# A graph network kernel: destination scores laid out in step order, and the feature table made ahead of the step data

## The chip, the cores and the metric

One core of one Trainium2 chip. The metric is the device time of one execution in microseconds (us); times before are the median, lowest and highest of three runs. A core has five engines that run side by side and are ordered by semaphores alone: PE (TensorE, matrix products into eight PSUM banks of 2 KB per partition), DVE (VectorE), ACT (ScalarE), POOL (GpSimd, which here issues the gathers) and SP (SyncE, which issues the other DMAs).

## The reference, cut to what matters

A graph with 1875 nodes and 60,000 edges, sorted by destination, goes through four layers; behind each stands a residual and a layer norm. The change touches the preparation of layer 0, a relational attention layer with 8 edge types and 4 heads:

```
feat_all = einsum('ni,rhid->rnhd', x, conv_weights)       # 8 relations, 4 heads, 64 each
el = sum(feat_all[type, src] * attn_l[type], -1)
er = sum(feat_all[type, dst] * attn_r[type], -1)
e  = leaky_relu(el + er, 0.2)
alpha = softmax of e over the edges of one destination
h  = segment_sum(alpha * feat_all[type, src], dst) + bias
x  = layernorm(x + h)
```

Layers 1 (message network with gates), 2 (two mean aggregations) and 3 (attention over heads) follow; layers 1 and 2 use a matrix that counts the edges between each pair of nodes.

## The kernel before

**Steps.** The 60,000 edges lie in 469 tiles of 128. A window is 16 destinations (`WINS` = 118 of them). A step is one pair of a tile and a window that meet: `STEPS` = 468 + 118 = 586 at most, in order. The kernel finds on the chip which window (`WS`) and which tile each step has; `IOT - WS` is the tile. `SEL` and `SEL16` are one-hot matrices of step against tile, by which PE picks for every step its tile's source numbers, destinations and keys.

**Feature table.** PE makes `feat_all` for 15 node tiles in 4 column blocks: 60 products of two inner halves (L1546), float32, each half in two passes in the trace. ACT copies each block out of PSUM (L578), appends the source scores (L568), SP stores it to `feat_table` in memory (L410), over 8 buffers. Scores of all nodes against both attention vectors come from `score_tables` (L1479), whose input `VL` DVE makes from `W0` and the two attention rows `AT` (L913, L914). The destination scores go to `er_table` (L402).

The dictionary `between` puts the other PE work into that loop, by the index ahead of which it stands: score tables at 10, `last_destinations` at 16, `windows_begun` at 19, the three `step_field` calls at 22, 24 and 27 (L1502), `step_keys` at 30, 32, 34, 36, 38 (L1519), `row_places` at 42 (L1529). DVE does its part of each (L950 to L989) while the table goes on.

**Gathers.** When all 60 blocks are stored (`row_dma[k]` at `fs_all[k]`), POOL gathers for every edge the row of 260 floats that belongs to its source and type: one indirect DMA for each of the 469 tiles (L547). The tiles come in parts of 4 and 3, the parts go round six places (`NPL`), that is 21 tiles. A place is free again when SP has stored the part to `edge_rows` (L418) and ACT has taken its scores by `collect` (L586). ACT runs its `collect` calls at fixed places of its program: from group 1 on, 5 for every 4 groups of the window stage, 38 in all; 5 behind it; the others spread over the count stage.

**Window stage** (L1575 to L1591 on PE). For each of 32 groups of 4 lanes (`NG`, `PG`) PE broadcasts the keys of all steps (`broadcast_keys`), DVE and ACT turn them into one-hot matrices `KO` in a ring of three (`compare`, L1041 to L1045; ACT L605, L607), and `er_group` multiplies each 128 steps' one-hots by 12 columns of `ERW`: 4 heads in three bf16 parts that sum to the float32 score. Which 12 columns, is read from the table `OFFP` into registers: a step's window times 12. `ERW` is `er_table` split by DVE (L1031 to L1035). DVE sums the parts (`sum_parts`, L1050). Of the 32 groups the first 19 (`GTAIL`) have 20 products, the others 16. ACT also zeroes part of the count matrix in each group. Behind it PE transposes and places the sums (L1605, L1616).

**Count stage** (L1626 on PE, L1084, L1085 and L1091 on DVE, L629 on ACT): 586 steps, each one product and one addition into the count matrix.

Of the kernel before, what the change touches and what calls it, by code (L numbers as in the profile page):

```python
# [23 lines left out]
BF16 = mybir.dt.bfloat16  # L24
# [10 lines left out]
P = 128  # L35
# [3 lines left out]
H = 4  # L39
# [128 lines left out]
def build(nc, rec, x, xT, edge0, w0, a0l, a0r, cols, hrow, wrel, brow, wih, w1, w2, w3, b3, wp1, bp1, wl1, bl1, wr1, wp2, bp2, wl2, bl2, wr2,  # L168
          wt3, a3l, a3r, out):
    ctx = ExitStack()  # L170
    with ctx:
# [103 lines left out]
        OFFP = EARLY[:, 45 * Q + 8:45 * Q + 8 + P * SC].bitcast(I32)  # L275
        ERF = EARLY[:, 48 * Q:48 * Q + WINS * H].rearrange("p (w h) -> p w h", h=H)
        ERG = EARLY[:, 49 * Q:49 * Q + WINS * H].rearrange("p (w h) -> p w h", h=H)
# [10 lines left out]
        ERW = AR[:, A_ERW:A_ERS].bitcast(BF16)  # L288
        ERWv = ERW.rearrange("p (w q h) -> p w q h", q=3, h=H)
# [20 lines left out]
        def chunk(at, k, wide):  # L310
# [37 lines left out]
            key_ev er_st er_ld erw_ready kc_ev oht er_mm er_red et_mm et_ev selt sc_mm flag_cmp flag_mm  # L348
# [30 lines left out]
        def _(sp):  # L379
# [6 lines left out]
            sp.dma_start(W0, w0.rearrange("(k p) n -> p k n", k=2)).then_inc(s["ld_w0"], 16)  # L386
            sp.dma_start(AT[:, 0, :], a0l.broadcast_to([P, R8 * D])).then_inc(s["ld_at"], 16)
            sp.dma_start(AT[:, 1, :], a0r.broadcast_to([P, R8 * D])).then_inc(s["ld_at"], 16)
            sp.dma_start(XT0, xT.rearrange("(k p) n -> p k n", k=2)).then_inc(s["ld_xt"], 16)
# [99 lines left out]
        def _(pool):  # L489
# [42 lines left out]
            pool.dma_start(ERF, er_t[0:NW * R8, :].rearrange("(w c) h -> c w h", c=P)).then_inc(s["er_ld"], 16)  # L532
# [6 lines left out]
            pool.wait_ge(s["sel_free"], 1)  # L539
            for m in range(NPB):  # L540
                k = m % NPL
                if m >= NPL:
                    pool.wait_ge(row_dma[k], fs_all[k] + 16 * (m // NPL))
                    pool.wait_ge(s["collected"], m - NPL + 1)
# [17 lines left out]
        def _(act):  # L562
# [26 lines left out]
            Z0 = 44 * Q  # L589
# [204 lines left out]
        def _(dve):  # L794
# [143 lines left out]
            link(v.memset(OFFP, 0))  # L938
            for c in range(SC):
                n = min(P, STEPS - P * c)  # L940
                v.tensor_scalar(OFFP.rearrange("p (a c) -> p a c", c=SC)[:, 0:n, c], WS[:, P * c:P * c + n], float(3 * H), None, ALU.mult)
# [5 lines left out]
            v.tensor_copy(FL16.rearrange("p f n -> p (f n)"), Fl[:, 0:3, :].rearrange("p f n -> p (f n)")).then_inc(s["sel_ready"], 1)  # L947

# [26 lines left out]
            for c in range(SC):  # L975
                link(v.tensor_scalar(SCOL[:, c:c + 1], pcol[:, 0:1], float(P * c), float(P), ALU.add, ALU.mult))
            for c in range(SC):
                n = min(P, STEPS - P * c)
                dve.wait_ge(s["key_mm"], c + 1)
# [931 lines left out]
```

## Time and profile before

| | us |
|---|---|
| median of 3 runs (lowest to highest) | 1828.06 (1821.54 to 1829.03) |
| span of the profiled execution | 1946.7 |
| own time of the profiled execution, beside the span | none is given |
| feature table and its insertions on PE | 22 to 154 |
| window stage | 164 to 404, and 404 to 428 behind it |
| count stage | 428 to 935 |
| softmax over destinations | 935 to 1016 |
| weighted rows scattered to nodes | 1016 to 1246 |
| layers 1, 2 and 3 | 1246 to 1947 |

In the profile busy time is the time in which an engine works; idle time in front of an instruction is put down to what released it. "issue" is idle time that ends with nothing that the profile shows. In a timeline a row is start, length, engine, line, operation, output and inputs, how many are merged, and in brackets the idle time before. "PEclk" or the clock is the share of full speed that PE was granted: 1.00 is 2.4 GHz, 0.50 is 1.2 GHz.

### The profile page before, as it was taken

How to read it: one execution, taken by the hardware profiler on the slowest of the kernel's cores; microseconds unless marked ns; L12 is line 12 of the kernel's file. 1: busy time of each engine (PE TensorE's matmuls, PEld its weight loads, DVE VectorE, ACT ScalarE, POOL GpSimd, SP SyncE). 2: the span in 40 equal slices, each digit the busy share in tenths (PEclk: the TensorE clock that was granted, in tenths of full speed). 3: DMA queues.
4: the chain of work that ended last, by engine and by line, in shares of the span. 5: the costliest groups of instructions: out<-in, count | busy, mean ns of one | idle time of the engine just before them, and what ended most of it. 6: DMA issues, size and time to landing. Idle time of an engine off the chain costs nothing.

```text
span 1946.7 us, 22362 instructions
## 1 busy us (share of the span) xinstructions
PE 1461.8 (75%) x5398; PEld 733.7 (38%) x5398; DVE 1153.3 (59%) x3024; ACT 786.8 (40%) x1243; POOL 531.3 (27%) x517
## 2 busy tenths in 40 slices
PE   5894765577666766666359999798999889989930
PEld 3342433231111111111237777554445444644620
DVE  5412432239888988898999999852181460450636
ACT  1331332237666766676200000035774527327121
POOL 0105555556757666775000000000000000000023
PEclk9996555575555555555559999899999989999975
DMA  3535455554545455554129888300000010000022
GB/s 149 166 141 170 143 164 166 173 162 142 177 150 177 150 166 170 173 172 151 44 84 307 270 271 269 96 1 24 1 1 1 0 33 1 1 11 1 1 61 63
DMA packets 84509, 223.94 MB, mean 115 GB/s; under 512 B 18456, under 2 KB 27588, under 8 KB 83908
## 3 DMA queue, kind: packets, MB, share of 16 engines
q1 hardware_dynamic: 60452, 158.01, 23.4%
q0 software_dynamic: 23968, 64.77, 12.6%
q8 instruction: 53, 0.87, 0.2%
q14 instruction: 36, 0.29, 0.0%
HBM read 140.09 MB, written 82.63 MB: 114 GB/s over the span
## 4 chain that ended last, share of the span: by engine, by line
PE 38%; DVE 15%; issue 6%; DVEq 2%; ACT 1%; DMA 1%; POOL 0%; another core or an unknown queue 0%; SPq 0%; POOLq 0%
PE bank L1750 15%; PE bank L1687 11%; PE bank L1770 2%; DVE arena L1126 2%; DVE arena L1084 2%; PE bank L1734 2%; DVE adjacency L1091 2%; PE bank L1709 1%; DVE arena L1085 1%; PE bank L1839 1%; PE bank L1836 1%; PE bank L1816 1%; DVE arena L1276 1%; DVE arena L1274 1%; DVE arena L1172 1%
## 5 line engine op out<-in xcount | busy, mean ns | idle before, releaser
L547 POOL DMA_INDIRECT arena<-feat_table,arena x469 | 494.5, 1054 | 365.6 <-issue 231.4
L1626 PE MATMUL bank<-arena 128*128 128x480 f16 x586 | 337.2, 577 | 165.9 <-DVE arena L1085 96.7
L629 ACT ACTIVATE arena<-bank 128x480 uint16<-128x480 f32 x586 | 332.6, 572 | 164.4 <-PE bank L1626 109.4
L1750 PE MATMUL bank<-arena 128*128 128x472 f16 x1440 | 291.4, 366 | 10.5 <-DVE arena L1276 6.5
L555 POOL DMA_INDIRECT arena<-al_table,edge_ends x15 | 14.3, 956 | 964.7 <-DMA al_table<-arena 960.4
L1091 DVE TENSOR_TENSOR adjacency<-adjacency,arena 128x480 uint16 x586 | 234.3, 400 | 38.8 <-issue 22.8
L1687 PE MATMUL bank<-arena 128*128 x966 | 229.5, 392 | 0.8 <-issue 0.3
L1626 PEld LDWEIGHTS bank<-arena 128*128 128x128 f16 x586 | 60.9, 104 | 442.4 <-issue 219.9
L1750 PEld LDWEIGHTS bank<-arena 128*128 128x128 bf16 x1440 | 141.8, 99 | 160.2 <-issue 12.4
L1085 DVE TENSOR_SCALAR arena<-iota,arena 128x480 f16<-128x480 f16 x586 | 199.0, 340 | 0.0
L1687 PEld LDWEIGHTS bank<-arena 128*128 128x128 f32 x966 | 174.0, 190 | 56.6 <-issue 35.3
L1182 DVE TENSOR_TENSOR arena<-arena 128x1024 f32<-128x1024 f32 x118 | 140.3, 1213 | 16.9 <-DMA arena<-edge_rows 15.2
L1084 DVE TENSOR_SCALAR arena<-iota,arena 128x128 f16<-128x128 f16 x586 | 145.4, 248 | 4.1 <-ACT adjacency L593 4.1
L722 ACT ACTIVATE arena<-adjacency 128x1888 f16<-128x1888 uint16 x30 | 108.8, 3633 | 45.9 <-PE bank L1750 45.9
L703 ACT ACTIVATE arena<-adjacency 128x1888 f16<-128x1888 uint16 x30 | 109.0, 3636 | 33.7 <-PE bank L1750 33.7
L1589 PE MATMUL bank<-arena 128*128 x588 | 75.9, 187 | 53.3 <-issue 47.7
L1546 PE MATMUL bank<-arena 128*128 128x512 f32 x240 | 111.4, 620 | 5.9 <-ACT arena L578 3.0
L605 ACT ACTIVATE arena<-bank 128x512 f16<-128x512 f32 x64 | 35.3, 597 | 173.6 <-remote 81.1
L1575 PE MATMUL bank<-adjacency,ident 128*128 128x512 f16 x128 | 67.4, 617 | 47.1 <-DVE arena L1041 35.5
L661 ACT ACT_TABLE_LOAD x2 | 2.6, 1283 | 239.8 <-DVE ln_mean_var L1228 239.8
L1297 DVE COPY arena<-bank 128x472 f32<-128x472 f32 x12 | 7.0, 642 | 143.4 <-PE bank L1750 143.3
L1589 PEld LDWEIGHTS bank<-arena 128*128 128x128 f16 x588 | 58.6, 105 | 86.4 <-issue 74.7
(289 smaller groups left out, 1544.6 us busy)
## 6 DMA issues: line engine op xcount, KB each, us to landing
arena<-edge_rows SPq DMA_DIRECT2D x117, 520.0 KB, 4.7
edge_rows<-arena SPq DMA_DIRECT2D x67, 520.0 KB
edge_rows<-arena SPq DMA_DIRECT2D x67, 390.0 KB
feat_table<-arena SPq DMA_DIRECT2D x60, 260.0 KB, 2.1
arena<-feat_table,arena POOLq DMA_INDIRECT x469
arena<-in_w SPq DMA_DIRECT2D x1, 2048.0 KB, 10.1
arena<-in_xT SPq DMA_DIRECT2D x1, 1920.0 KB, 18.3
arena<-in_x SPq DMA_DIRECT2D x1, 1792.0 KB
```

What stands on the lines that cost most here:

```text
L547: g.indirect_dma_start(out=PLACE[k][:, t - lo, :], out_offset=None, in_=feat_t, in_offset=bass.IndirectOffsetOnAxis(ap=IE[:, t:t + 1], axi ...
L629: a.activation(EV[st % AS].rearrange("p r k -> p (r k)"), PS[4 + st % 4][:, 0:R2 * KW], ACT.Copy)\
L703: a.activation(chunk(CH1, c % 2, wide), ADJ[:, r, :].rearrange("p (n s) -> p n s", s=SH)[:, :, sh], ACT.Copy).then_inc(s["chunk_ready"], 1)
L1084: v.tensor_scalar(OHS[st % AS], iota128[:, :], lo, None, ALU.is_equal)
L1085: v.tensor_scalar(OHK[st % AS], iota480[:, :], key, None, ALU.is_equal).then_inc(s["a_oh"], 1)
L1091: v.tensor_tensor(dst, dst, EV[st % AS], ALU.add).then_inc(s["a_add"], 1)
L1182: v.tensor_tensor(rows, rows, al, ALU.mult).then_inc(s["r_wgt"], 1)
L1546: ins = mm(PS[c][:, :], XT0[:, k, P * t:P * (t + 1)], W0[:, k, 512 * c:512 * (c + 1)], start=(k == 0), stop=(k == 1))
L1589: ins = mm(PS[4 + g % 2][:, 3 * H * k:3 * H * (k + 1)], KO[g % 3][:, lo:lo + P], ERW[:, bass.ds(offs[k], 3 * H)], start=True, stop=True)
L1626: mm(PS[4 + st % 4][:, 0:R2 * KW], OHS[st % AS], OHK[st % AS], start=True, stop=True).then_inc(s["a_mm"], 1)
L1687: mm(BANKS[:, bass.ds(out_at, D)], OHR[:, (st // RG) % ORING, P * (st % RG):P * (st % RG + 1)], FBf[:, bass.ds(places[st % RK] >> 12, D)], ...
L1750: ins = mm(PS[4 * fo + j][:, 0:CW], m[:, P * fo:P * (fo + 1)], ch[:, CW * j:CW * (j + 1)], start=(c == 0 and q == 0), stop=(c == n - 1 and ...
```

## The change

Three things change together.

1. PE picks, for every step and once, the destination scores of the step's window: `step_scores` multiplies the scores (118 windows on the partitions, `ERH`) by the one-hot matrix of window against step (`SELW`), in float32, for 4 heads, into banks 4 to 7; DVE splits the result into three bf16 parts (`split_step_scores`) in `ERQ`, seen as `ERK` by product. `er_group` then reads its 12 columns at a place fixed in the program: column `P * c + PG * g + j` of each of 12 rows. `OFFP`, its DVE work, the register loads and `ERW` go. The read of `er_table` has the windows on the partitions.
2. `step_keys`, `step_field` and `row_places` leave the `between` dictionary and stand behind the table, with the keys first, and `step_scores` last. DVE evacuates the keys before the fields. Banks are handed on by waits that are new: `step_field` 1 on all keys, `step_scores` on `sel_free` and the keys, the first broadcast on `flag_ready` 2. The first four parts of the gathers no longer wait for `sel_free`; the third slot waits for `key_mm`.
3. SP loads `XT0` right behind `W0` and ahead of the two attention rows.

ACT zeroes 36 instead of 44 blocks of 512 columns during the window stage and the rest behind it.

```diff
-        OFFP = EARLY[:, 45 * Q + 8:45 * Q + 8 + P * SC].bitcast(I32)
-        ERF = EARLY[:, 48 * Q:48 * Q + WINS * H].rearrange("p (w h) -> p w h", h=H)
-        ERG = EARLY[:, 49 * Q:49 * Q + WINS * H].rearrange("p (w h) -> p w h", h=H)
+        ERT = EARLY[0:WINS, 48 * Q:49 * Q]
+        ERH = EARLY[0:WINS, 49 * Q:50 * Q].rearrange("p (h c) -> p h c", h=H)
+        SELW = EARLY[:, 4 * Q:4 * Q + STEPS]
+        ERR = EARLY[:, 8 * Q:8 * Q + H * STRIDE].rearrange("p (h s) -> p h s", h=H)
+        ERS3 = EARLY[:, 36 * Q:36 * Q + 3 * H * STRIDE // 2].bitcast(BF16)
+        ERQ, ERK = ERS3.rearrange("p (q h s) -> p q h s", q=3, h=H), ERS3.rearrange("p (k s) -> p k s", k=3 * H)
...
-        ERW = AR[:, A_ERW:A_ERS].bitcast(BF16)
-        ERWv = ERW.rearrange("p (w q h) -> p w q h", q=3, h=H)
...
             sp.dma_start(W0, w0.rearrange("(k p) n -> p k n", k=2)).then_inc(s["ld_w0"], 16)
+            sp.dma_start(XT0, xT.rearrange("(k p) n -> p k n", k=2)).then_inc(s["ld_xt"], 16)
             sp.dma_start(AT[:, 0, :], a0l.broadcast_to([P, R8 * D])).then_inc(s["ld_at"], 16)
             sp.dma_start(AT[:, 1, :], a0r.broadcast_to([P, R8 * D])).then_inc(s["ld_at"], 16)
-            sp.dma_start(XT0, xT.rearrange("(k p) n -> p k n", k=2)).then_inc(s["ld_xt"], 16)
...
-            pool.dma_start(ERF, er_t[0:NW * R8, :].rearrange("(w c) h -> c w h", c=P)).then_inc(s["er_ld"], 16)
+            pool.dma_start(ERT, er_t[0:NW * R8, :].rearrange("(w c) h -> w (c h)", c=P)).then_inc(s["er_ld"], 16)
...
-            pool.wait_ge(s["sel_free"], 1)
             for m in range(NPB):
                 k = m % NPL
+                if m == 2 * (NSLOT - 1):
+                    pool.wait_ge(s["key_mm"], SC)
...
-            Z0 = 44 * Q
+            Z0 = 36 * Q
...
-            link(v.memset(OFFP, 0))
-            for c in range(SC):
-                n = min(P, STEPS - P * c)
-                v.tensor_scalar(OFFP.rearrange("p (a c) -> p a c", c=SC)[:, 0:n, c], WS[:, P * c:P * c + n], float(3 * H), None, ALU.mult)
+            v.tensor_scalar(SELW, WS, pcol[:, 0:1], None, ALU.is_equal)
...
+            v.memset(ERQ[:, :, :, STEPS:STRIDE], 0.0)
+            dve.wait_ge(s["er_ld"], 16)
+            v.tensor_copy(ERH, ERT.rearrange("p (c h) -> p h c", h=H)).then_inc(s["ers_in"], 1)
+            for c in range(SC):
+                link(v.tensor_scalar(SCOL[:, c:c + 1], pcol[:, 0:1], float(P * c), float(P), ALU.add, ALU.mult))
+            for c in range(SC):
+                n = min(P, STEPS - P * c)
+                dve.wait_ge(s["key_mm"], c + 1)
+                v.tensor_scalar(TCOL[0:n, c:c + 1], PS[6 + c % 2][0:n, P:P + 1], 1.0 / P, None, ALU.mult)
+                if n < P:
+                    v.memset(KEY16[:, c, :], -1.0)
+                    link(v.memset(TMP[:, 0:1], 0.0))
+                v.tensor_scalar(KEY16[0:n, c, :], PS[6 + c % 2][0:n, 0:P], SCOL[0:n, c:c + 1], None, ALU.subtract)\
+                 .then_inc(s["key_ev"], 1)
...
-            for c in range(SC):
...
-            dve.wait_ge(s["key_mm"], SC)
...
+            def split_step_scores(n, lo, hi, src):
+                dve.wait_ge(s["ers_mm"], n)
+                hi_, mid, low = (ERQ[:, q, :, lo:hi] for q in range(3))
+                rest = ERR[:, :, lo:hi]
+                link(v.tensor_copy(hi_, src))
+                v.tensor_tensor(rest, src, hi_, ALU.subtract).then_inc(s["ers_ev"], 1)
+                dve.wait_ge(s["ers_ev"], n)
+                link(v.tensor_copy(mid, rest))
+                return v.tensor_tensor(low, rest, mid, ALU.subtract)
+            split_step_scores(1, 0, 512, BANKS[:, 4 * 512:8 * 512].rearrange("p (h s) -> p h s", h=H))
+            split_step_scores(2, 512, STEPS, PS[7][:, 0:H * (STEPS - 512)].rearrange("p (h s) -> p h s", h=H)).then_inc(s["erw_ready"], 1)
...
-            dve.wait_ge(s["er_ld"], 16)
...
-            link(v.tensor_copy(ERWv[:, :, 0, :], ERF))
-            link(v.tensor_tensor(ERG, ERF, ERWv[:, :, 0, :], ALU.subtract))
-            link(v.tensor_copy(ERWv[:, :, 1, :], ERG))
-            link(v.tensor_tensor(ERF, ERG, ERWv[:, :, 1, :], ALU.subtract))
-            v.tensor_copy(ERWv[:, :, 2, :], ERF).then_inc(s["erw_ready"], 1)
...
             def step_field(n, f):
-                if n == 0:
-                    pe.wait_ge(s["sel_ready"], 1)
+                if n == 1:
+                    pe.wait_ge(s["key_ev"], SC)
                 if n >= 2:
                     pe.wait_ge(s["fld_ev"], n - 1)
                 select(lambda g: FL16[:, f, P * g:P * (g + 1)], 4 + 2 * (n % 2)).then_inc(s["fld_mm"], 1)
             def step_keys(c):
-                pe.wait_ge(s["fld_ev"], 2)
+                if c == 0:
+                    pe.wait_ge(s["sel_ready"], 1)
...
-            between = {TABS_AT: score_tables, 16: last_destinations, 19: windows_begun, 22: lambda: step_field(0, 0),
-                       24: lambda: step_field(1, 2), 27: lambda: step_field(2, 1)}
-            between[42] = row_places
-            between.update({30 + 2 * c: (lambda c=c: step_keys(c)) for c in range(SC)})
+            between = {TABS_AT: score_tables, 16: last_destinations, 19: windows_begun}
+            def step_scores(n):
+                if n == 0:
+                    pe.wait_ge(s["ers_in"], 1)
+                    pe.wait_ge(s["sel_free"], 1)
+                    pe.wait_ge(s["key_ev"], SC)
+                    for h in range(H):
+                        ins = mm(PS[4 + h][:, 0:512], ERH[:, h, :], SELW[0:WINS, 0:512], start=True, stop=True)
+                else:
+                    pe.wait_ge(s["ers_ev"], 1)
+                    for h in range(H):
+                        ins = mm(PS[7][:, (STEPS - 512) * h:(STEPS - 512) * (h + 1)], ERH[:, h, :], SELW[0:WINS, 512:STEPS], start=True, stop=True)
+                ins.then_inc(s["ers_mm"], 1)
...
+                step_keys(c)
+            for n, f in enumerate((0, 2, 1)):
+                step_field(n, f)
+            row_places()
+            for n in range(2):
+                step_scores(n)
...
+            pe.wait_ge(s["flag_ready"], 2)
...
-                offs = offsets(PE, PG * SC * g, PG * SC, 3 * H * (WINS - 1), OFFP)
...
-                                 ERW[:, bass.ds(offs[k], 3 * H)], start=True, stop=True)
+                                 ERK[:, :, P * c + PG * g + j], start=True, stop=True)
```

## Rows read from the trace of the kernel before

**Rows 1.** The page, its first line.
```profile
span 1946.7 us, 22362 instructions
```

**Rows 2.** Windows: length; busy of PE, PEld, DVE, ACT, POOL; clock; DMA.
```profile
158.00:164.00 6.00, 0.88 (x3) 0.64 (x4) 4.59 (x10) 0.00 (x0) 4.78 (x5) 0.50 0.29 77
...
164.00:404.00 240.00, 141.66 (x792) 80.30 (x790) 74.69 (x130) 69.45 (x153) 142.10 (x150) 0.51 0.53 167
...
404.00:428.00 24.00, 20.62 (x54) 10.63 (x55) 4.23 (x10) 8.43 (x14) 13.60 (x14) 0.81 0.50 151
...
428.00:935.00 507.00, 341.10 (x600) 63.59 (x599) 442.08 (x1772) 341.94 (x677) 333.86 (x301) 0.51 0.51 160
...
1016.00:1246.00 230.00, 229.21 (x965) 173.47 (x964) 205.86 (x182) 0.00 (x0) 0.00 (x0) 0.99 0.82 266
```

**Rows 3.** Groups by line in 164:404 (count, busy, mean ns, idle, releasers).
```profile
L547 POOL DMA_INDIRECT arena<-feat_table,arena x150 | 142.8, 952 | 98.0 <-ACT arena L586 56.5 <-issue 41.5
```

**Rows 4.** The same view in 428:935.
```profile
L547 POOL DMA_INDIRECT arena<-feat_table,arena x301 | 333.9, 1109 | 157.3 <-issue 86.4 <-ACT arena L586 70.9
```

**Rows 5.** Timeline of PE in 196:212.
```profile
198.56 0.58 PE L1575 MATMUL bank<-adjacency,ident 128*128 128x512 f16 x1
...
202.78 0.58 PE L1575 MATMUL bank<-adjacency,ident 128*128 128x512 f16 x1
...
209.14 0.24 PE L1589 MATMUL bank<-arena 128*128 x3 [1.19 <-issue]
```

**Rows 6.** What the gaps of L1589 in 163:404 ended with (us, times).
```profile
  issue: 122.4, 149
```

**Rows 7.** Loads of registers (L362) by what they read, min/median/max ns.
```profile
L362 PEldq TENSOR_LOAD <-adjacency x32: 1227/1365/2531, 166.7 to 398.0; - x32
```

**Rows 8.** Timeline of PE in 20:165.
```profile
21.96 20.02 PE L1546 MATMUL bank<-arena 128*128 128x512 f32 x40 [2.95 <-DMA arena<-in_xT]
...
79.99 1.17 PE L1502 MATMUL bank<-adjacency 128*128 128x512 f16 x8 [3.05 <-DVE adjacency L947]
...
81.00 3.67 PE L1546 MATMUL bank<-arena 128*128 128x512 f32 x8
...
96.96 1.06 PE L1519 MATMUL bank<-adjacency,arena 128*128 128x129 f32 x8
...
97.85 3.60 PE L1546 MATMUL bank<-arena 128*128 128x512 f32 x8
...
122.84 31.06 PE L1546 MATMUL bank<-arena 128*128 128x512 f32 x72
...
163.71 0.58 PE L1575 MATMUL bank<-adjacency,ident 128*128 128x512 f16 x1 [2.96 <-issue]
```

**Rows 9.** Timeline of DVE in 19:162.
```profile
19.66 2.28 DVE L913 TENSOR_TENSOR adjacency<-arena,adjacency 128x2048 f32<-128x2048 f32 x1
...
86.57 0.47 DVE L958 TENSOR_SCALAR adjacency<-arena 128x586 f32<-128x586 f32 x1
...
96.30 0.66 DVE L973 SCALAR_TENSOR_TENSOR arena<-adjacency 128x483 int32<-128x483 int32 x1
...
123.70 0.68 DVE L993 TENSOR_TENSOR arena<-arena 128x508 f32<-128x508 f32 x1
...
154.82 0.68 DVE L1003 COPY adjacency<-bank 4x512 f32<-4x512 f32 x1 [28.52 <-PE bank L1554]
...
160.88 0.16 DVE L1030 CAST unsorted_flag<-bank 128x1 int32<-128x1 f32 x1 [0.77 <-PE bank L1557]
```

**Rows 10.** Timeline of POOL in 157:200.
```profile
157.83 1.01 POOL L547 DMA_INDIRECT arena<-feat_table,arena  x1 [98.88 <-issue]
...
196.31 0.94 POOL L547 DMA_INDIRECT arena<-feat_table,arena  x1 [6.79 <-ACT arena L586]
```

**Rows 11.** Timeline of ACT in 160:430.
```profile
169.82 0.25 ACT L586 ACTIVATE arena<-arena 128x16 f32<-128x16 f32 x1
...
426.97 1.16 ACT L593 ACTIVATE adjacency<-ones 128x1160 f32<-128x1160 f32 x1
```

More of the change, by code:

```diff
@@ L347, in build @@
             p_mm p_ev hi_ready cnt_red cnt_mm big_mm o_mm o_ready nrm_done h_ready pool_gate vl3_done t_mm t_ev t_st key_mm
-            key_ev er_st er_ld erw_ready kc_ev oht er_mm er_red et_mm et_ev selt sc_mm flag_cmp flag_mm
+            key_ev er_st er_ld ers_in ers_mm ers_ev erw_ready kc_ev oht er_mm er_red et_mm et_ev selt sc_mm flag_cmp flag_mm
             flag_ready srt_oh srt_hist srt_add srt_pre srt_a srt_b srt_c srt_d srt_e srt_put srt_link
@@ L973, in _ @@
             v.scalar_tensor_tensor(RTAB, IDI, float(FW * PACK), WSR, ALU.mult, ALU.add).then_inc(s["steps_done"], 1)
-            for c in range(SC):
[L976 to L979, printed above, removed]
-                v.tensor_scalar(TCOL[0:n, c:c + 1], PS[6 + c % 2][0:n, P:P + 1], 1.0 / P, None, ALU.mult)
-                if n < P:
-                    v.memset(KEY16[:, c, :], -1.0)
-                    link(v.memset(TMP[:, 0:1], 0.0))
-                v.tensor_scalar(KEY16[0:n, c, :], PS[6 + c % 2][0:n, 0:P], SCOL[0:n, c:c + 1], None, ALU.subtract)\
-                 .then_inc(s["key_ev"], 1)
-            dve.wait_ge(s["key_mm"], SC)
             dve.wait_ge(s["djr_mm"], 1)
             v.scalar_tensor_tensor(DJR, WSR, -float(P) / D, PS[4][:, 0:RSTEPS], ALU.mult, ALU.add).then_inc(s["sel_free"], 1)
+            def split_step_scores(n, lo, hi, src):
[9 more added lines that the diff above has]
+            split_step_scores(2, 512, STEPS, PS[7][:, 0:H * (STEPS - 512)].rearrange("p (h s) -> p h s", h=H)).then_inc(s["erw_ready"], 1)
             same, sameb = (FL[:, j, :].rearrange("p (g e) -> p g e", g=GR) for j in range(2))
@@ L1548, in _ @@
                 ins.then_inc(s["feat_mm"], 1)
+            for c in range(SC):
+                step_keys(c)
[4 more added lines that the diff above has]
+                step_scores(n)
             pe.wait_ge(s["flags_in"], 1)
```

## Prediction

> **What bounds the kernel now.** I read the page first (the length of the span), then windows of the kernel's stages, then groups by line inside two of them, then the timelines of PE, POOL, DVE and ACT around the edited code. The reader should see four things.
>
> The profiled execution spans 1946.7 us [rows 1]; it has no other time of its own. The timed runs have a median of 1828.06 us (1821.54 to 1829.03), so the profile is 118.6 us longer. A measurement of this kernel tells a change of about 0.5%, 9.1 us, from none.
>
> The window stage (32 groups of L1575 to L1591, with `compare` and `sum_parts` on DVE) fills 164 to 404 us, and there no engine is full: PE 142 of 240 us busy, DVE 75, ACT 69, POOL 142. The scatter stage 1016 to 1246 is 229 of 230 us of PE and holds no slack [rows 2].
>
> All that time POOL issues gathers. One takes 0.952 us plus the 0.3 us of issue idle that lies before it, 1.25 us; 56.5 us of POOL's idle time in the stage ends with ACT's L586, that is with a buffer that `collect` frees [rows 3]. Beside the busier DVE of the count stage one takes 1.109 plus 86.4/301 = 0.29 us, 1.40 us [rows 4]. ACT collects 38 parts inside the 32 groups and 5 behind them: 151 tiles. So the two stages up to 428 us have a floor of 151 gathers by 1.25 to 1.28, 189 to 193 us from the first.
>
> The groups themselves come at two paces. From one group's first L1575 to the next is 4.22 us where nothing is in the way; in other groups the 20 products of L1589 trickle, three of them and then 1.2 us of nothing [rows 5]. The gaps before L1589 that end with nothing the profile shows are 122.4 us in 149 pieces [rows 6]. Groups at 4.2 us (19 of them; 13 without the tail form are a little shorter) would need about 130 us, 240 were taken: some 110 us of trickling.
>
> Where can 118.6 us of a timed run be missing? Not in the scatter stage. If the trickling is absent or short in timed runs, the stages up to 428 end at their gather floor: 157.8 + 192 + 2 for a landing = 352, 76 us sooner. The count stage (507 us, DVE 442 of it busy [rows 2], gathers 318 by 1.40 = 445) can give back about 40 more. 76 + 40 = 116. I find no other place, so I take it that **in timed runs the window stage is bound by the gathers, not by PE**. This is an inference from two times, and all chances hang on it.
>
> **The change, part by part.**
>
> Register loads of `er_group`. One load of 20 offsets takes 1.365 us, 32 times, 43.7 us [rows 7]; the 20 register operations per group go too. The clean pace of 4.22 us holds them already, four broadcasts at about 0.53 and 20 products at about 0.11 us fill it, so I count them at nothing there. What hides them is the gathers: 1.25 parts per group, 4.4 tiles by 1.27 = 5.5 us, against 4.2. If that cover is gone they are worth up to the whole trickling (rival 1). The Trainium skill, "Runtime: NRT & Kernel Launch", section "Instruction fetch mechanics", puts such a load at about 200 ns a register: 4.0 us for 20, where the trace has 1.365. By the page a group takes 4.2 - 1.4 + 4.0 = 6.8 us, the stages up to 428 end at 163.7 + 32 by 6.8 + 24 = 405 and the change wins some 405 - 363 = 42 us; by the trace the load fits under the gathers. The trace decides, and what the page would make of the time lies inside rival 1.
>
> Input order. xT is loaded ahead of the two attention rows of 1 MB each. PE's first table product waits for xT until 21.96; its index transposes end near 19.0, so it can start 3 us sooner [rows 8]. But DVE's L913 starts at 19.66 from those rows [rows 9], which now land about when xT did, near 22. `score_tables` needs all of DVE's four pairs, so it moves from 41.4 to about 40.5: gain 0.9 us, no more.
>
> Insertions out of the table. PE loses a wait of 3.05 us, three fields of 81.00 - 79.99 = 1.0 each, five keys of 97.85 - 96.96 = 0.89, and the row places, 0.82: 11.3 us. The table, paced by PE (72 instructions in 31.06 us, 0.43 each), ends at 153.7 now [rows 8] and at 153.7 - 11.3 - 0.9 = T = 141.5 then. The last store lands and POOL starts as now 4.1 us behind: 157.83 [rows 10] becomes 145.6, **12.2 us sooner**. POOL no longer waits for `sel_free`; the third slot waits for the keys, at T + 5, with 14 gathers in between: free.
>
> But buffers hold 6 parts, 21 tiles. POOL issues them by 145.6 + 27 = 172 and then needs ACT's first collect, which is behind `erw_ready` and PE's first broadcast. Today that broadcast starts at 163.71, because all step work lies under the table. Now it lies behind T, in series:
> keys, 5 by 0.89 and the last evacuation: T + 5.4. Fields to DJ: T + 7.7. Field algebra: 86.57 to 96.96 less a wait of 2.9 is 7.5: T + 15.3 [rows 9]. Row places and DJR: 1.6 + 0.7: T + 17.6.
> Step scores, an operation that the trace lacks: 4 heads by 2 passes of 512 columns, 8 by 0.43 = 3.4 us at 2.4 GHz, 6.9 at 1.2 GHz. The split on DVE: two passes over 4x512 from PSUM at 2.3 us (a copy of 512 from PSUM is 0.68, L1003; 2048 from SBUF 2.28, L913), a cast at 1.2 and a subtraction at 2.3: 8.2; then the last 74 steps, 1.8. T + 31.0 or 34.5.
> Flags L992 to L999 2.6, transposes 1.1, DVE and PE up to L1030 from 154.82 to 161.04, 6.2 [rows 9]: T + 41 or 44.4. The five casts of ERW (about 2.7 us, from L1030's end to L1575) fall away.
> So the first broadcast starts at 182.5 or 186, **19 to 22 us later** than 163.71. From it to the first collect are 6.1 us (169.82 - 163.71) [rows 8, 11], and one more until POOL reacts: gathers resume at 190 or 193.
>
> The clock between the two values: 512 columns take 0.43 us while the table runs [rows 8], which is 2.4 GHz, and the granted clock is 0.50, 1.2 GHz, in 158 to 164 us [rows 2], where PE has stood idle for most of the time since 154.8. The new chain leaves PE idle for 7 us before the row places and between its later pieces, so I take 1.2 GHz and 193. The Trainium skill, "TensorE: Matmul & The Clock Gate", section "HAM oscillation — how this bites in real kernels", speaks against serial pieces with idle time between them for just this reason; the trace agrees.
>
> In timed runs gathers go on unbroken today: tile 22 starts at 157.8 + 21 by 1.27 = 184.5. It would start at 193.2: **+8.7 us**, or +5.3 at full clock. A shorter first part of zeroing leaves longer pieces later: 9888/5 = 1978 instead of 1158 columns, which take 1.16 us [rows 11], so 0.6 to 0.8 us on the last. Sum: +6 to +9.4 us. The count stage and all behind it shift with that.
>
> **1837 us** is 1828.1 + 9. Against the profile: the groups should stop trickling, 118 us of excess should shrink, and the span should be 1946.7 - (428 - 363) = about 1882.
>
> **Rivals.**
> 1. Timed runs are bound by PE's trickling too, and it goes with the register operations. For it: 122.4 us stand in the trace, between register operations. Against: the 118.6 us then lack a place. The stages end at 363 instead of up to 428: 1763 at most, more likely 1790 to 1810, as part of the excess must be there. It decides as soon as timed runs spend over 9 us more than 352 + 9.
> 2. Trickling stays, in profile and timed runs, without register operations, while the loop starts 22 us later: +22, 1850. Place: the first broadcast. For it: the count stage on DVE has such spells too.
> 3. Deeper cover than I see: PE at 2.4 GHz, DVE overlap: +2, within 0.5%, 1830. It goes with the forecast.
>
> **Chances.** Gather-bound, forecast and rival 3 together, 0.62; its own range 1830 to 1844. As 9 us is the bound, it splits: slower 0.29, same 0.32, faster 0.01. Rival 1: 0.25, of it faster 0.23, same 0.02. Rival 2: 0.13, nearly all slower. Slower 0.41, same 0.34, faster 0.25. Range for 8 in 10: rival 2 and the upper half of rival 1, 1785 to 1850.
>
> **What would show it.** First gather near 146, POOL idle from 172 to about 191; first L1575 near 185; step scores at 6.9 us; groups every 5.5 us with ACT's collects waiting for gathers, not for PE; count stage from about 363. Wrong if POOL is idle less than 12 us there, if groups still trickle, or if the timed runs gain what the span gains.

## The result, and the profile after

The changed kernel takes 1841.23 us (median of 6 runs, 1834.53 to 1845.78), the kernel before 1826.57 (6 runs, 1819.95 to 1830.49): ratio 1.0084, 95% interval 1.0059 to 1.0109, **slower by 0.84%**. 1837 was forecast, and 14.7 us were lost where 9 were forecast. Slower had been the likeliest of the three signs (0.41).

The page of the changed kernel, its first line (against [rows 1]):

```profile
span 1844.0 us, 21770 instructions
```

Its windows (columns as in [rows 2]): the table, the step data behind it, the window stage, the count stage.

```profile
22.00:158.00 136.00, 124.02 (x366) 63.70 (x364) 42.53 (x74) 41.70 (x120) 9.46 (x11) 0.94 0.37 132
158.00:190.00 32.00, 14.06 (x40) 6.72 (x41) 19.75 (x38) 0.72 (x2) 13.91 (x13) 0.61 0.41 129
190.00:362.00 172.00, 109.49 (x848) 46.23 (x846) 77.13 (x149) 78.01 (x168) 127.33 (x132) 0.61 0.65 199
362.00:835.00 473.00, 341.82 (x606) 65.78 (x605) 440.51 (x1767) 343.32 (x678) 351.68 (x317) 0.51 0.57 180
```

The timeline of its PE, 18 to 190 us (start, length, line, tiles, idle before and what ended it), against [rows 8]:

```profile
19.05 18.47 PE L1566 MATMUL bank<-arena 128*128 128x512 f32 x40
40.65 12.04 PE L1488 MATMUL bank<-adjacency,arena 128*128 128x64 f32 x60 [3.13 <-DVE adjacency L916]
...
142.99 4.62 PE L1529 MATMUL bank<-adjacency,arena 128*128 128x129 f32 x40
147.45 3.26 PE L1511 MATMUL bank<-adjacency 128*128 128x512 f16 x24
158.45 1.77 PE L1539 MATMUL bank<-adjacency 128*128 128x483 f16 x4 [7.74 <-DVE arena L987]
161.02 5.49 PE L1549 MATMUL bank<-adjacency 118*128 118x512 f32 x8 [0.80 <-issue]
171.22 1.75 PE L1553 MATMUL bank<-adjacency 118*128 118x74 f32 x8 [4.71 <-DVE adjacency L998]
179.06 1.87 PE L1581 MATMUL bank<-ident,lane_ends 128*4 128x128 f32 x8 [6.09 <-DVE lane_ends L1014]
186.31 0.59 PE L1584 MATMUL bank<-unsorted_count,ones 128*128 128x1 f32 x2 [5.38 <-DVE arena L1029]
187.41 0.59 PE L1603 MATMUL bank<-adjacency,ident 128*128 128x512 f16 x1 [0.51 <-issue]
```

Keys, fields, row places, step scores and flags now stand in series behind the table, PE waits for DVE between them, and the first broadcast comes at 187.41 where [rows 8] have 163.71. POOL in the same view (against [rows 10]):

```profile
147.10 1.01 POOL L549 DMA_INDIRECT arena<-feat_table,arena  x1 [88.10 <-issue]
...
173.55 2.02 POOL L549 DMA_INDIRECT arena<-feat_table,arena  x1 [0.30 <-issue]
194.76 0.94 POOL L549 DMA_INDIRECT arena<-feat_table,arena  x1 [19.19 <-issue]
```

And ACT's first collect (against [rows 11]):

```profile
193.41 0.22 ACT L588 ACTIVATE arena<-arena 128x16 f32<-128x16 f32 x1
```

POOL starts sooner, issues 21 tiles, and stands idle for 19.19 us until ACT's first collect has freed a buffer. From there to the end of the window stage its gathers are 1.27 us apart on average. In the window stage the groups no longer trickle, and their 20 products take 0.7 us; what PE waits for most is ACT, and ACT for gathers (groups by line in 190:360; L588 is ACT's collect, which waits for a gathered part to land):

```profile
L549 POOL DMA_INDIRECT arena<-feat_table,arena x130 | 126.0, 969 | 58.5 <-issue 55.4 <-ACT arena L588 3.0
L1603 PE MATMUL bank<-adjacency,ident 128*128 128x512 f16 x124 | 65.1, 566 | 52.8 <-ACT arena L607 42.4 <-DVE arena L1050 9.8
L1616 PE MATMUL bank<-adjacency,arena 128*128 128x12 bf16 x588 | 21.4, 183 | 8.2 <-DVE arena L1054 8.0
L588 ACT ACTIVATE arena<-arena 128x16 f32<-128x16 f32 (+1 forms) x42 | 9.0, 216 | 88.9 <-DMA arena<-feat_table,arena 88.9
```

### The profile page after: what moved, and what is told of

Its sections match the earlier page's. It is cut to its first block, busy times and chain, and to the rows that moved or that the text cites. A ratio compares the mean times of both kernels' runs of the same rounds, so it can differ in the third digit from the quotient of the medians.

```text
span 1844.0 us, 21770 instructions
## 1 busy us (share of the span) xinstructions
PE 1427.9 (77%) x5414; PEld 703.7 (38%) x5414; DVE 1156.6 (63%) x3024; ACT 787.6 (43%) x1243; POOL 534.4 (29%) x517
## 4 chain that ended last, share of the span: by engine, by line
PE 48%; DVE 23%; issue 15%; POOL 6%; DMA 3%; DVEq 2%; ACT 2%; SPq 0%; POOLq 0%; ACTq 0%
PE bank L1777 16%; PE bank L1714 12%; POOL arena L549 6%; PE bank L1566 4%; DVE arena L1093 4%; DVE arena L1094 3%; DVE adjacency L1100 3%; PE bank L1797 2%; DVE arena L1135 2%; PE bank L1761 2%; PE bank L1736 1%; DVEq L363 1%; DMA arena<-feat_table,arena 1%; PE bank L1866 1%; PE bank L1863 1%
## 5 line engine op out<-in xcount | busy, mean ns | idle before, releaser
L549 POOL DMA_INDIRECT arena<-feat_table,arena x469 | 501.4, 1069 | 254.5 <-issue 239.6
L1714 PE MATMUL bank<-arena 128*128 x966 | 229.2, 393 | 0.6 <-issue 0.3
L1653 PEld LDWEIGHTS bank<-arena 128*128 128x128 f16 x586 | 60.9, 104 | 408.1 <-DVE arena L1094 317.9
L1714 PEld LDWEIGHTS bank<-arena 128*128 128x128 f32 x966 | 175.5, 191 | 54.6 <-issue 32.7
L1566 PE MATMUL bank<-arena 128*128 128x512 f32 x240 | 106.6, 605 | 1.6 <-ACT arena L580 1.6
L1198 DVE TENSOR_TENSOR arena<-iota,arena 128x1024 f32<-128x1024 f16 (+1 forms) x61 | 73.8, 1210 | 9.1 <-PE bank L1714 9.1
L580 ACT ACTIVATE arena<-bank 128x512 f32<-128x512 f32 x60 | 35.8, 597 | 80.8 <-PE bank L1566 75.4
L1566 PEld LDWEIGHTS bank<-arena 128*128 128x128 f32 x240 | 46.6, 195 | 59.4 <-issue 56.8
```

What stands on the lines that cost most here:

```text
L549: g.indirect_dma_start(out=PLACE[k][:, t - lo, :], out_offset=None, in_=feat_t, in_offset=bass.IndirectOffsetOnAxis(ap=IE[:, t:t + 1], axi ...
L1566: ins = mm(PS[c][:, :], XT0[:, k, P * t:P * (t + 1)], W0[:, k, 512 * c:512 * (c + 1)], start=(k == 0), stop=(k == 1))
L1653: mm(PS[4 + st % 4][:, 0:R2 * KW], OHS[st % AS], OHK[st % AS], start=True, stop=True).then_inc(s["a_mm"], 1)
L1714: mm(BANKS[:, bass.ds(out_at, D)], OHR[:, (st // RG) % ORING, P * (st % RG):P * (st % RG + 1)], FBf[:, bass.ds(places[st % RK] >> 12, D)], ...
```

## The experiments

All times are medians. A ratio is to the runs of the kernel before that were made beside the kernel, and compares all runs; it can differ by up to 0.3% from the quotient of the two medians. The places in time are read from each kernel's timelines, one profiled execution of each; "count stage" is its first product and its last addition. "Order" is point 2 of the change without the step scores; "fixed places" is the changed kernel's `er_group` with the step scores that it needs (point 1).

| kernel | us | ratio (95%) | first gather | POOL's breaks over 3 us | count stage | last gather |
|---|---|---|---|---|---|---|
| before, profiled again | 1821.0 (one) | | 156.1 | none | 351.0 to 814.2 | 806.9 |
| changed | 1841.2 | 1.0084 (1.0059 to 1.0109) | 147.1 | one, 19.2 | 361.4 to 834.6 | 814.9 |
| fixed places alone | 1835.0 | 1.0042 (1.0022 to 1.0063) | 161.5 | none | 354.5 to 827.8 | 808.0 |
| order alone | 1819.5 | 0.9965 (0.9942 to 0.9987) | 145.0 | one, 8.2 | 348.6 to 811.1 | 803.8 |
| changed, early collects | 1822.2 | 0.9986 (0.9966 to 1.0007) | 147.3 | none | 342.8 to 814.7 | 794.9 |
| before, fewer collects | 1845.4 | 1.0100 (1.0074 to 1.0127) | 155.8 | eight | 326.2 to 834.7 | 841.3 |
| changed, loads back | 1840.7 | 1.0079 (1.0050 to 1.0109) | 145.8 | one, 21.5 | 361.7 to 829.0 | 810.0 |
| order and early collects | 1812.7 | 0.9934 (0.9913 to 0.9956) | 142.5 | none | 338.1 to 801.9 | 794.6 |
| changed, new balance | **1793.9** | **0.9846 (0.9815 to 0.9876)** | 145.6 | none | 300.2 to 785.6 | 792.1 |
| order, new balance | 1832.5 | 1.0036 (1.0010 to 1.0062) | 145.8 | eight | 347.6 to 823.0 | 829.7 |
| input order alone | 1828.8 | 1.0011 (0.9989 to 1.0032) | 161.0 | none | 355.4 to 819.2 | 811.9 |
| changed, DVE padded | 1841.3 | 1.0080 (1.0051 to 1.0109) | 145.8 | one, 21.5 | 363.6 to 830.6 | 811.7 |
| before, zeroing split | 1827.8 | 1.0006 (0.9988 to 1.0024) | 155.4 | none | 350.3 to 814.1 | 806.8 |

**The kernel before, profiled once more** (no edit).

> The kernel before, profiled once more. If its profile is longer than its timed runs by itself (something about its register loads under the profiler): span near 1940 again. If the 118 us belonged to that one execution: span near 1826, window stage ended near 355, first gather 157.8, POOL without breaks.

Its page:

```profile
span 1819.3 us, 22362 instructions
```

Its windows, the window stage and the count stage:

```profile
162.00:351.00 189.00, 161.75 (x852) 93.23 (x853) 82.56 (x157) 79.22 (x168) 143.61 (x150) 0.56 0.69 211
351.00:815.00 464.00, 342.15 (x611) 66.48 (x609) 434.07 (x1760) 343.49 (x677) 359.90 (x316) 0.51 0.58 183
```

Its PE at the score tables (timeline):

```profile
41.48 6.81 PE L1479 MATMUL bank<-adjacency,arena 128*128 128x64 f32 x60
```

Its window stage in groups by line (164:330):

```profile
L547 POOL DMA_INDIRECT arena<-feat_table,arena x132 | 126.5, 958 | 40.2 <-issue 38.4 <-ACT arena L586 1.8
L1589 PE MATMUL bank<-arena 128*128 x588 | 75.2, 189 | 17.0 <-DVE arena L1041 12.1 <-issue 2.5 <-DVE arena L1050 1.2
L1575 PE MATMUL bank<-adjacency,ident 128*128 128x512 f16 x125 | 64.5, 615 | 9.8 <-ACT arena L605 9.6
```

The 118.6 us belonged to that one execution, not to the register operations: here the register loads take 1.72 us (median) and there is no trickling, with 2.5 us of "issue" before L1589 where [rows 6] have 122.4. What was in that execution is not known; none of the later profiles of kernels with register loads shows it. The count stage starts at 351.0; the prediction had inferred 352. That is 79.7 us sooner than in the first profile (430.7), and the stage takes 463.2 us instead of 507.4; the prediction had put the excess at 76 and 40. This profile, not [rows 1 to 6], is the one to compare with.

**Fixed places alone.** Input order as before, the step work between the table's products:

```
+between.update({22 + 2 * c: (lambda c=c: step_keys(c)) for c in range(SC)})
+between.update({32 + 2 * n: (lambda n=n, f=f: step_field(n, f)) for n, f in enumerate((0, 2, 1))})
+between[46] = row_places
+between.update({50 + 4 * n: (lambda n=n: step_scores(n)) for n in range(2)})
```

> Changed kernel with its input order put back and with keys, fields, row places and step scores put back between the table's products (the fixed places alone, no register loads). Theory (timed runs of the window stage are bound by the gathers; the register loads are worth nothing): the table grows by the step scores' 3.4 us, first gather near 161, first broadcast near 165, ahead of the seventh part's turn; 1830 us, ratio 1.002 to the kernel before (1.000 to 1.005). Rival 1 (timed runs trickle on PE between register operations): 1763 to 1810, ratio 0.965 to 0.99. By both, the profile of this kernel is no longer far longer than its timed run, if the register operations are what stretches the profile of the kernel before; if that profile's 118 us have another cause, a gap can stay.

1835.0, within the range: rival 1 is out, since nothing was won by the loads' going. The medians are 9.6 us apart. In the two profiles, of the 13.6 us between the last additions (814.2, 827.8), 3.5 lie before the count stage, as forecast, and 10.1 in it: 473.3 us instead of 463.2. That was not forecast.

**Order alone.** The kernel before, its `between` cut to three entries, `step_keys`, `step_field`, `row_places` behind the loop:

> Kernel before with keys, fields and row places moved behind the table and POOL's wait moved to the third slot (the order alone; register loads and the five casts stay, input order as before). Theory (what costs is the late first broadcast, and only as far as it outlasts the 21 tiles of cover): table ends 11 us sooner, first gather near 146.5, first broadcast near 173 (no step scores, no split, but the casts), POOL idle about 6 us from 173 to 180, tile 22 4 us sooner than in the kernel before: 1822 us, ratio 0.9975 (0.995 to 1.000). Rival (moving PE's work out of the table costs by itself, whatever the cover): slower, ratio 1.004 to 1.008.

1819.5, as the theory said: POOL's first gather at 145.0 (insertions out: 11.1 us sooner), one break of 8.2 us, the count stage 2.4 us sooner (4 forecast for tile 22, which came 3.3 sooner). The order by itself is no loss: its shorter chain outlasts the buffers too, by 8.2 us, but the table's earlier end pays for that. With step scores and split in the chain it no longer does.

**Early collects.** The changed kernel, on ACT:

```
+for m in range(LEAD):          # LEAD = 8
+    collect(m)
 act.wait_ge(s["erw_ready"], 1)
-for m in range(GC_UP * (g - 1) // GC_DOWN if g else 0, GC_UP * g // GC_DOWN):
+for m in range(collects(g - 1) if g else LEAD, collects(g)):   # LEAD + 30 * g // 31
```

> Changed kernel in which ACT collects the first 8 parts as they land, ahead of its wait for the split step scores, and 30 in the groups (38 by the end of the stage, as now). Theory (the 19.2 us in which POOL stands idle between gather 21 and 22 are passed on whole to the end of the window stage and of the kernel): gathers unbroken from 147 on, window stage ends near 343 instead of 362, 1822 us, ratio 0.9975 to the kernel before (0.995 to 1.000), 0.9895 to the changed kernel. Rival (the loss comes from the late loop itself, on PE, DVE and ACT; the gathers follow): 1841, no change.

1822.2, with no break: 18.6 us of the count stage's start came back, for a break of 19.2. The idle of POOL was passed on whole. The loop itself, as late as ever (187.6), was never what counted.

**Order and early collects.** The same edit in the kernel with the order alone (5 parts, then 33 in 31 groups).

> Kernel before with the order alone, and ACT collects the first 5 parts as they land, ahead of its wait for the casts of the destination scores (38 parts by the end of the stage, as now). Theory (the gathers set the end from the first one on): the 8.2 us in which POOL stood idle at 172 with the order alone go, 1811 us, ratio 0.992 (0.989 to 0.996). Rival (the count stage on DVE sets the end from there on and takes up the gain): ratio 0.9965 as with the order alone.

1812.7, near the forecast: the gathers end at 794.6, the additions at 801.9. It is the fastest kernel here without step scores.

**Fewer collects in the kernel before.** `GC_UP, GC_DOWN = 2, 3` instead of `5, 4`.

> Kernel before with 2 collects per 3 groups instead of 5 per 4 (20 instead of 38 parts by the end of the window stage; the other 18 fall to the count stage). Theory (timed runs of the window stage wait for gathers, PE's clean pace is 4.2 us a group): stage ends near 323 instead of 352, the count stage is then held by the gathers until about 800 instead of 820: 1806 us, ratio 0.989 (0.985 to 0.995). Rival 1 (the stage is bound by PE's trickling in timed runs too): the stage ends where it did, the count stage has more gathers: ratio 1.000 or above.

1845.4: my forecast was wrong. The window stage ended at 326.2, near the 323 expected and 25 us sooner, so before's window stage is bound by gathers and not by PE; but a buffer comes free only with a collect. POOL starved in eight breaks, tile 151 went out at 393.8 instead of 346.4, and the gathers then held the count stage to 834.7.

**New balance.** The changed kernel with `LEAD = 8` and `2, 3`:

> Changed kernel with the first 8 parts collected as they land and then 2 parts per 3 groups (28 parts instead of 38 by the end of the groups). Groups can run at some 2.7 us here, so the window stage should end near 297 instead of 343; the count stage is then held by the gathers (469 from 147 on at 1.42 us): ends near 810 instead of 815, 1817 us, ratio 0.995. If the count stage loses by waiting for gathers as it did with fewer collects in the kernel before: ratio 1.00 to 1.01.

1793.9, faster than both kernels, by 1.5% against the one before, and 23 us below the forecast of 1817. The stage's end came as forecast (300.2 against 297). The gathers came sooner: 469 of them from 145.6 on are 1.38 us apart on average, not 1.42, and end at 792. Groups are 2.79 us apart ((272.3 - 185.7)/31, from first broadcast to first broadcast); with two collects in three groups that still frees 0.84 tiles per us (3.5 by 2/3 over 2.79), which is more than the 0.79 that POOL issues. The stages overlap anew: the count stage starts 42.6 us sooner than with early collects alone and takes 14 us longer beside more gathers (485.4 instead of 471.9). Windows 186:300 and 300:786:

```profile
186.00:300.00 114.00, 95.46 (x852) 47.41 (x851) 78.40 (x154) 75.77 (x150) 87.18 (x89) 0.76 0.67 208
300.00:786.00 486.00, 305.84 (x607) 65.62 (x606) 441.42 (x1764) 303.96 (x687) 380.29 (x348) 0.51 0.60 191
```

**The same balance with the order alone**, that is with the register loads and the products whose place a register names.

> Kernel before with the order alone, the first 8 parts collected as they land and then 2 parts per 3 groups: the balance that gave 1793.9 us in the changed kernel, but with the register loads. Theory (what the removed register loads give is a faster group, worth nothing while groups wait for gathers, and worth much once they don't): groups at 4.2 us instead of 2.8, the window stage ends near 326 instead of 300, the count stage on DVE near 326 + 463 = 789 with the gathers near 795: 1806 us, ratio 0.989. Rival (the balance alone gives the gain, the loads cost nothing here either): 1794, ratio 0.982.

1832.5: neither forecast. Groups are 4.61 us apart ((316.3 - 173.3)/31), so the same collects free 0.51 tiles per us, and POOL waits (its waits in 173:348, total, times, longest):

```profile
POOL arena L556 <- ACT arena L595: 35.0, 15, 6.7
```

The balance alone is a loss: it costs 13 us against the order alone (1819.5) and 20 against order and early collects (1812.7). With short groups it gives 28 us (1822.2 to 1793.9). Against the fastest kernel without step scores it gives 18.9 (1812.7 to 1793.9); other balances were not tried for either kernel, so what the short groups are worth at the best balance of each is open. The timelines show the largest part of why groups are short: 20 products in 0.71 us from fixed places, 2.29 us from places in registers, both where the granted clock is 0.50. PE in the changed kernel:

```profile
254.71 0.71 PE L1616 MATMUL bank<-adjacency,arena 128*128 128x12 bf16 x20 [0.38 <-DVE arena L1054]
```

And in this one:

```profile
206.09 2.29 PE L1603 MATMUL bank<-arena 128*128 x20
```

Another part is the clock. Windows 190:290 of this kernel, and then of the new balance in the changed kernel:

```profile
190.00:290.00 100.00, 97.50 (x584) 59.97 (x582) 56.00 (x95) 48.90 (x99) 62.70 (x66) 0.50 0.58 178
190.00:290.00 100.00, 81.46 (x811) 40.91 (x809) 71.38 (x133) 68.44 (x141) 76.53 (x78) 0.74 0.67 207
```

There a broadcast takes 0.50 us on average instead of 0.62. Why the clock is granted higher in the one kernel, no run separates from the shorter groups; nor do the runs separate the register loads from the places in registers, which come and go together.

**Loads back.** The changed kernel, with a table of step numbers:

```
+offs = offsets(PE, PG * SC * g, PG * SC, STEPS - 1, OFFP)
-         ERK[:, :, P * c + PG * g + j], start=True, stop=True)
+         ERK[:, :, bass.ds(offs[k], 1)], start=True, stop=True)
```

> Changed kernel with the register loads put back: er_group loads 20 numbers again and PE takes each column of the split scores at the place that the register names. Theory A (register loads hide under the gathers): no slower than the changed kernel. Theory B (the count stage of all kernels without the loads had one short stall in each turn of 32 steps, 473 us against 462 in the kernel with the order alone, because PE's program before its count loop is 612 instructions shorter): with the loads back the stall goes, 1831 us, ratio 1.003 to the kernel before. If the stall comes from another part of the change, 1841. Rival 1 (the loads cost time in timed runs): 1850 or more.

1840.7 beside 1841.2: register loads and slower products cost nothing at before's balance (theory A). Theory B fell: the stalls are still there (15 comparisons over 0.45 us, 21 in the changed kernel's profile, 4 in the second profile of the kernel before), and the median did not move, though this profile's count stage is 6 us shorter (467.3). So the stalls do not come from the fixed places as such, which this kernel lacks; it has the step scores.

**Input order alone.** The XT0 line ahead of the two AT lines.

> Kernel before with the input order alone: xT loaded ahead of the two attention rows. PE's first table product starts 3 us sooner, DVE's products with the attention rows 2 us later, the score tables wait for these. Theory: 0.9 us at the first gather, 1826, ratio 0.9995 (0.997 to 1.002). Rival (the table is paced from its first product on): 3 us, ratio 0.9984.

No measurable difference in the median (+1.3 us, and by the interval anything from 2 us less to 6 more). But the profile goes the other way from the theory: the first gather stands at 161.0 instead of 156.1, the count stage starts at 355.4 instead of 351.0. PE in 18:54:

```profile
18.75 19.62 PE L1546 MATMUL bank<-arena 128*128 128x512 f32 x40
40.38 13.06 PE L1479 MATMUL bank<-adjacency,arena 128*128 128x64 f32 x60 [2.01 <-DVE adjacency L914]
```

The score tables start 1.1 us sooner and take 13.06 us instead of 6.81: PE has waited 2 us before them and runs them at 1.2 GHz. The granted clock of the window 20:60 is 0.79 here and 1.00 in the kernel before's second profile. The Trainium skill, "TensorE: Matmul & The Clock Gate", section "HAM oscillation — how this bites in real kernels", names waits between bursts as what drops the clock; the trace agrees here. It does not happen at every wait: in the kernel before's second profile PE waits as long in the same stretch, and the granted clock stays at 1.00 behind it, whereas in its first profile the same wait is followed by 0.50 from 56 to 60 us.

```profile
54.77 7.13 PE L1546 MATMUL bank<-arena 128*128 128x512 f32 x16 [2.99 <-ACT arena L578]
```

**DVE padded.** The changed kernel with `for i in range(120): v.memset(JNK[:, i:i + 1], 0.0)` in DVE's wait for the keys.

> Changed kernel with 120 memsets of one column each on DVE in the 62 us in which it waits for the keys, so that DVE's program before its count loop is 120 instructions longer and nothing else differs. Theory B' (the short stall in each turn of the count loop, one 480-column comparison of 528 instead of 331 ns at the same place of every turn, hangs on where the loop lies in DVE's program): the stall moves or goes; if it goes, the count stage takes 464 instead of 473 us, 1832 us, ratio 1.003 to the kernel before. If the stall stays at its place in the turn, it does not hang on that: 1841, ratio 1.008.

1841.3. What was to be explained is one long comparison per turn. DVE in the kernel with the fixed places alone (timeline):

```profile
418.15 0.33 DVE L1094 TENSOR_SCALAR arena<-iota,arena 128x480 f16<-128x480 f16 x1
...
418.98 0.53 DVE L1094 TENSOR_SCALAR arena<-iota,arena 128x480 f16<-128x480 f16 x1
...
419.90 0.33 DVE L1094 TENSOR_SCALAR arena<-iota,arena 128x480 f16<-128x480 f16 x1
```

And in the kernel before, its second profile, where the comparisons of a turn are alike:

```profile
507.76 0.34 DVE L1085 TENSOR_SCALAR arena<-iota,arena 128x480 f16<-128x480 f16 x1
...
508.50 0.34 DVE L1085 TENSOR_SCALAR arena<-iota,arena 128x480 f16<-128x480 f16 x1
```

It stays in the padded kernel, a step or two further on in the turn. Where the loop lies in DVE's program does not make it or unmake it.

**Zeroing split.** The kernel before with `Z0 = 36 * Q`.

> Kernel before with the split of ACT's zeroing as in the changed kernel: the first part ends at column block 36 instead of 44, so each of the five later pieces is 1978 instead of 1158 columns. My step (longer pieces put back the count stage's first addition): first addition 1.5 us behind the first product of the stage plus 0.8, 1827, ratio 1.000 to 1.001. Theory C (the zeroing is also where the changed kernel's count stage gets its short stalls and its 473 instead of 463 us): ratio 1.003 to 1.005. If the stage takes 463 us here too, the zeroing has nothing to do with the stalls.

1827.8, count stage 463.8 us, first addition 1.2 us behind the first product, as with `44 * Q`. In this kernel the longer pieces cost nothing that shows, and make no stalls. In the changed kernel's profile they are not shown to be free: there DVE's first one-hot of the count stage waits for ACT's last piece (1.84 us long instead of 1.16), and the first addition comes 2.7 us behind the first product (364.04 and 361.36).

```profile
359.61 0.45 DVE L1093 TENSOR_SCALAR arena<-iota,arena 128x128 f16<-128x128 f16 x1 [5.01 <-ACT adjacency L595]
364.04 0.41 DVE L1100 TENSOR_TENSOR adjacency<-adjacency,arena 128x480 uint16 x1 [0.37 <-ACT arena L631]
```

Fixed places alone and early collects are the same in this (2.8 us); loads back and DVE padded, with the same pieces, have 1.2.

## Why the prediction was right, point by point

**The window stage is bound by gathers in timed runs: right.** It was inferred from two times. The second profile shows the count stage starting at 351.0 (352 inferred), putting the loads back changes nothing (1840.7 beside 1841.2), and with fewer collects to wait for the stage of the kernel before ends 25 us sooner. Wrong was the forecast for the changed kernel's span, 1882: it took part of the 118.6 us to be a property of the profile. It was none; 1844.0 is the timed run's length less 1.8 us.

**Register loads are worth nothing: right at this balance of collects, and only there.** Removing them and the places in registers makes a group 2.8 instead of 4.3 to 4.6 us once fewer collects are asked for in the stage (4.3 with fewer collects in the kernel before, 4.6 with the order and the new balance). The new balance is then worth 28 us, and the kernel is 18.9 us faster than the best one without step scores.

**Input order, a gain of 0.9 us: wrong in its mechanism, and small.** I let the score tables start sooner and forgot what the wait before them does to the clock. 0.8 us was won at their start (41.48 to 40.65) and 5.2 lost in their length (12.04 instead of 6.81); in the kernel with the input order alone the first gather comes 4.9 us later, where 0.9 sooner was forecast. Its median, 1.0011, can't be told from 1. The six profiles of kernels with the new input order have score tables of 10.7 to 13.1 us, all others 6.8.

**Insertions, 11.3 us out of the table: right.** 11.1 in the kernel with the order alone (156.1 to 145.0), 13.6 and 10.3 in the two others with the order alone and other collects, 9.0 in the changed one, where the slower score tables take some back. The sum took the table's end as 153.7, where [rows 8] give 153.9; that is of no weight.

**The chain behind the table: right, its last tenth by luck.** From the table's end (143.15) to the first broadcast 44.3 us, predicted 44.4 at 1.2 GHz; the step scores took 5.49, predicted 6.9 at that clock or 3.4 at the other, and the granted clock rose from 0.50 to 1.00 in the midst of them; the split 8.1, predicted 8.2. What the step scores took less, the flags behind the split took more: 11.0 us from 176.4 to the broadcast, predicted 9.9. POOL resumed at 194.8, predicted 193.2, after a break of 19.2, predicted 21 (172 to 193).

**The shift of +8.7 us: right in mechanism, and confirmed by taking it away** (early collects: 18.6 us back). Tile 22 starts at 194.8 against 183.3, +11.4, and the count stage at 361.4 against 351.0, +10.4; predicted +8.7, and +9.4 with the zeroing. The zeroing alone did nothing in the kernel before; in the changed kernel a share of up to 0.7 us is not ruled out.

**"The count stage and all behind it shift with that": the step that was mis-sized.** It does not shift only, it grows: 473 us in the changed kernel, 473 with the fixed places alone, 472 with early collects, 467 with the loads put back and with DVE padded, against 462.5 to 463.9 in five kernels without step scores (before again, order alone, order and collects, input order, zeroing). So some 4 to 10 us come with the step scores, in a stage that the diff doesn't touch, and also where the products' places stand in registers (loads back). Each figure is one execution; the changed kernel's and the fixed places' were the longest of their timed runs, and the medians of the changed, the loads-back and the padded kernel are alike (1841.2, 1840.7, 1841.3), so 467 against 473 is no effect of those two edits.

Of the 10.1 us between 473.3 and 463.2, 1.5 lie ahead of the first addition, 5.0 at the long comparison and its neighbours (about 0.28 us in each of 17 turns), and 3.5 at the turns' ends, of which 7 in 18 are 0.4 to 0.9 us longer. Of the 14.7 us between the medians, 10.4 are there when the count stage starts (9.4 forecast), which leaves 4.3 for the count stage and what is behind it (nothing forecast). The fixed places alone lose 9.6 us where 3.5 lie ahead, early collects win 3.3 where the count stage starts 8.2 sooner. Neither PE's register loads, nor the place of the loop in DVE's program, nor the zeroing makes the long comparisons. What does stays open. Not tried: the other form of the load of the destination scores, the extra steps on DVE one by one.

**Rivals and chances.** Rival 1 is out by the fixed places alone (1835, not 1763 to 1810). Rival 2 (trickling stays) is out: there was none outside one execution. Rival 3 (deeper cover) is out: 19.2 us of idle are there, where under 12 were named as the sign against the forecast. That "slower" was the likeliest sign owed something to rival 2: within the gather-bound case, which came true, the prediction gave "same" 0.32 and "slower" 0.29, and the interval's lower end, 1.0059, is close to the 0.5% that parts them.

## What to carry to other kernels

When work is moved from under a long stage to behind it, count how far the buffers carry whoever runs ahead: 21 tiles covered 27 us of a chain of 44. Before explaining where a profile is longer than the timed runs, take a second profile of the same kernel. And where a change makes an engine faster that wasn't the bound, look for the constant that had been set for its old speed: here the collects per group, worth 28 us after the change and a loss before it.

## What the runs showed of the hardware

- One profiled execution was 118.6 us longer than timed runs of the same kernel, with PE's products spread out by gaps that end with nothing the profile shows; the next profile was 1819.3. The other profiled executions lie within the scatter of their kernel's timed runs.
- 20 products of 12 columns take 0.71 us from places written in the program and 2.29 us from places in registers, at the same granted clock of 0.50 (timelines of the changed kernel and of order, new balance).
- A wait of 2 to 3 us before PE's score tables went with a granted clock of 0.50 in them and with nearly double their length, 12.04 and 13.06 instead of 6.81 us. A wait of 2.99 us a little later, in the kernel before's second profile, left the clock at 1.00.
- A 480-column comparison on DVE is lengthened from 0.33 to 0.53 us once in most turns of a loop, in kernels with the step scores, and not in those without, though the text of that stage and the places of its buffers are the same. The cause is open.
